# Retention on one core: the products of scores and v moved ahead of the output's projection in tiles 3 to 7, the state's products behind the next qk projection, and both ends of retention reordered

## What was changed

In steps 3 to 7 own_transposed(s - 1) moves in front of out_project(s - 3), and in steps 3 to 6 state_product(s) behind the projection of q and k; VectorE's keep_state and add_state follow behind the rotation in steps 4 to 6. The transposition of the output of tile 3 moves from step 5 into step 6. The last step is a function of its own, which transposes the normalised tokens of the first half into banks 0 and ACC, with a wait for one block of the mask only. VectorE takes under_root, normalise and rest_of_tokens earlier in three steps, statistics are split over two steps, and GpSimd swaps the inverse root with residual_base of step 6.

```diff
--- before.py
+++ after.py
@@ -833,7 +833,10 @@
                 if t % NCH == NCH - 1:
                     return
                 pe.wait_ge(v_kept, 2 * (t + 1))
-                if t > 1:
+                if t >= 3:
+
+                    pe.wait_ge(oT_done, t)
+                elif t > 1:
                     pe.wait_ge(oT_done, t - 1)
                 elif t == 1:
                     pe.wait_ge(st_mul, 1)
@@ -846,9 +849,11 @@
             def own_transposed(t):
 
 
-                if t + 1 < T and (t + 1) % NCH < NCH - 1:
+                if t < 2:
                     pe.wait_ge(st_mul, states(t + 1) + 1)
-                elif t > 0:
+                elif t % NCH < NCH - 1:
+                    pe.wait_ge(st_mul, states(t) + 1)
+                if t > 0:
                     pe.wait_ge(oT_done, t)
                 for b in range(NB):
                     pe.wait_ge(att_done, NB * t + b + 1)
@@ -890,6 +895,22 @@
                                  k == 0, k == KD - 1)
                 last.then_inc(proj_done, 1)
 
+            def last_tile(s):
+
+
+                own_transposed(s - 1)
+                out_project(s - 3)
+                scores(s)
+                for k, bank in enumerate((0, ACC)):
+                    if k == 1:
+                        pe.wait_ge(att_done, NB * s + 1)
+                    for t in range(TH):
+                        pe.wait_ge(y_done, 2 * T + t + 1)
+                        last = nc.tensor.transpose(ps[:, bank, t * P:(t + 1) * P], y[:, t, k * P:(k + 1) * P], ident[:])
+                    last.then_inc(yT_done, 1)
+                numerators(s - 1)
+                out_transposed(s - 2)
+
             def retention():
 
 
@@ -900,26 +921,30 @@
                 project(0, "vg")
                 for s in range(T):
                     heads_transposed(s)
-                    state_product(s)
+                    if s == T - 1:
+                        last_tile(s)
+                        break
+                    if s == NCH + 2:
+                        out_transposed(s - 3)
+                    if s < 3:
+                        state_product(s)
+                    else:
+                        own_transposed(s - 1)
+                        out_project(s - 3)
                     if s == 1:
                         transpose_tokens(1, 1, banks=(3, 1))
+                    project(s + 1, "qk")
                     if s >= 3:
-                        out_project(s - 3)
-                    if s < T - 1:
-                        project(s + 1, "qk")
+                        state_product(s)
                     scores(s)
-                    if s >= 1:
+                    if 1 <= s < 3:
                         own_transposed(s - 1)
                     if s == 1:
                         pe.wait_ge(ylo_done, 8)
-                    if s < T - 1:
-                        project(s + 1, "vg")
-                    elif s == T - 1:
-                        pe.wait_ge(att_done, NB * (T - 1) + KD)
-                        transpose_tokens(2, 0)
+                    project(s + 1, "vg")
                     if s >= 1:
                         numerators(s - 1)
-                    if s >= 2:
+                    if s >= 2 and s != NCH + 1:
                         out_transposed(s - 2)
                 own_transposed(T - 1)
 
@@ -1215,7 +1240,7 @@
                     if s < T - 1:
                         keep_v(s + 1)
                     else:
-                        head_of_tokens(2, 0, final_w)
+                        head_of_tokens(2, 0, final_w, (0, ACC))
                     if s >= 1:
                         squares(s - 1)
 
@@ -1415,7 +1440,7 @@
                 nc.vector.tensor_tensor(o_g[:], o_n[:], sgate[:, t % KEEP, :], ALU.mult).then_inc(og_done, 1)
 
             def mlp():
-                rest_of_tokens(2, 0, final_w)
+                rest_of_tokens(2, 0, final_w, (0, ACC))
                 under_root(T - 2)
                 rest_of_output(T - 3)
                 add_output(T - 3)
@@ -1538,21 +1563,28 @@
                 moe_residual("moe0", [2, 3])
                 statistics(1, x, of_half(1), after_pairs(0))
                 for s in range(T):
+                    if s == T - 1:
+                        under_root(s - 2)
                     if s >= 3:
                         rest_of_output(s - 3)
-                    if s >= 2:
+                    if 2 <= s < T - 1:
                         under_root(s - 2)
-                    if s % NCH < NCH - 1:
+                    if s < 3:
                         keep_state(s)
                         add_state(s)
+                    if s == T - 1:
+                        normalise(2, of_half(0), z, rms, False)
                     if s >= 3:
                         add_output(s - 3)
+                    if s == T - 2:
+                        statistics(2, z, [TH - 1], added)
+                    if s == 1:
+                        rest_of_tokens(1, 1, retn_w, (3, 1))
                     if s + 1 < T:
                         rotate(s + 1)
-                    if s == 1:
-                        rest_of_tokens(1, 1, retn_w, (3, 1))
-                    elif s == T - 1:
-                        normalise(2, of_half(0), z, rms, False)
+                    if s > 3 and s % NCH < NCH - 1:
+                        keep_state(s)
+                        add_state(s)
                     if s == 0:
                         normalise(1, of_half(1), x, rms, True)
                     mask_scores(s, 0)
@@ -1561,8 +1593,8 @@
                         scale_heads(s - 2)
                     mask_scores(s, 2)
                     mask_scores(s, 3)
-                    if s == T - 2:
-                        statistics(2, z, of_half(0), added)
+                    if s == T - 3:
+                        statistics(2, z, range(TH - 1), added)
 
 
             nc.vector.memset(cos_t[:, 0, :], 0.0).then_inc(warm_set, 1)
@@ -1730,11 +1762,14 @@
                         add_rotated(s + 1)
                     if s >= 2:
                         gate_output(s - 2)
-                    residual_base(s)
+                    if s == T - 1:
+                        residual_base(s - 1)
+                    if s == T - 2:
+                        inverse_root(2, of_half(0), "rms")
+                    else:
+                        residual_base(s)
                     if s in (2, 3):
                         rest_down(MOE + s - 2, s - 2)
-                    elif s == T - 2:
-                        inverse_root(2, of_half(0), "rms")
 
 
 
```

## The program it belongs to

```python
x = x + 0.5 * _L0_ffn_ref(_layernorm(x), ...)
x = x + _L0_attn_ref(_layernorm(x), ...)
x = x + 0.5 * _L0_ffn_ref(_layernorm(x), ...)

# _L0_attn_ref
h = rms(x, retn_norm_w)
q, k, v, g = h @ q_w, h @ k_w * scaling, h @ v_w, h @ g_w      # q, k, v split into heads
qr, kr = theta_shift(q, sin, cos), theta_shift(k, sin, cos)
qk = jnp.einsum('bhsd,bhtd->bhst', qr, kr) * mask              # causal, with a decay for each head
denom = jnp.clip(jnp.abs(jnp.sum(qk, axis=-1, keepdims=True)), 1.0, None)
o = jnp.einsum('bhst,bhtd->bhsd', qk / denom, v_h)
o = silu(g) * rms(o)                                           # rms for each head
x = residual + o @ out_w
h = rms(x, final_norm_w)
return x + gelu(h @ fc1_w + fc1_b) @ fc2_w + fc2_b
```

## Where the time went without the edit

| | before |
|---|---|
| median of 3 runs | 454.1 us (453.77 to 454.12) |
| the profiled execution: time, span | 453.78 us, 451.7 us |
| TensorE busy | 440.2 us, 97% of the span |
| VectorE busy | 282.2 us, 62% |
| ScalarE busy | 209.9 us, 46% |
| GpSimd busy | 176.0 us, 39% |
| chain of waits that ended last | PE 83%, DVE 9%, POOL 3%, issue 2%, ACT 2% |
| power to f on GpSimd (8 times) | 2917 ns each |
| granted clock of TensorE | 1.00 |

### Its profile

The page is one execution under the profiler, slowest core; times in us unless marked ns, Lnnn a source line. Parts: engine busy times, 40 slices in busy tenths (PEclk is TensorE's granted clock), DMA queues, the critical chain, the costliest instruction groups (busy, mean ns, idle before and its releaser), DMA issues.

```text
span 451.7 us, 8524 instructions
## 1 busy us (share of the span) xinstructions
PE 440.2 (97%) x2818; PEld 372.0 (82%) x2818; DVE 282.2 (62%) x534; ACT 209.9 (46%) x389; POOL 176.0 (39%) x173
## 2 busy tenths in 40 slices
PE   8999999999999999999989999999999999999997
PEld 3778888888888887678768997878888888888886
DVE  5745755555555488977786677585554555555546
ACT  4574343343354433444357676765434434434432
POOL 5225622122134225487878776550212212212210
PEclk9999999999999999999999999999999999999999
DMA  8414443345635020000001232340334335334202
GB/s 264 115 52 148 122 122 104 101 119 168 225 118 128 25 70 3 1 0 2 1 2 48 72 111 87 111 128 14 119 98 134 94 96 135 94 94 137 95 22 94
DMA packets 46667, 41.49 MB, mean 92 GB/s; under 512 B 4320, under 2 KB 37360, under 8 KB 46640
## 3 DMA queue, kind: packets, MB, share of 16 engines
q1 hardware_dynamic: 46336, 40.92, 30.5%
q10 hardware_dynamic: 304, 0.21, 0.2%
HBM read 39.94 MB, written 1.18 MB: 91 GB/s over the span
## 4 chain that ended last, share of the span: by engine, by line
PE 83%; DVE 9%; POOL 3%; issue 2%; ACT 2%; DMA 1%; POOLq 0%; DVEq 0%; ACTq 0%
PE ps L500 26%; PE ps L504 26%; PE ps L502 26%; DVE y L1250 2%; POOL f L1715 1%; DVE att L1495 1%; DVE stats L1240 1%; PE ps L825 1%; PE ps L856 1%; DVE hid L1335 1%; PE ps L532 1%; DVE yT_lo L1263 1%; DMA x<-in_x 1%; POOL rstd L1615 1%; DVE yT_lo L1265 1%
## 5 line engine op out<-in xcount | busy, mean ns | idle before, releaser
L500 PE MATMUL ps<-yT_hi,gu_hi 128*128 128x512 f32 (+1 forms) x292 | 115.8, 396 | 0.0
L504 PE MATMUL ps<-yT_lo,gu_hi 128*128 128x512 f32 (+1 forms) x292 | 114.8, 393 | 0.0
L502 PE MATMUL ps<-yT_hi,gu_lo 128*128 128x512 f32 (+1 forms) x292 | 114.8, 393 | 0.0
L1348 DVE TENSOR_TENSOR hT_lo<-hid,hT_hi 128x512 fp32r<-128x512 f32 x71 | 64.5, 908 | 69.3 <-ACT hT_hi L1054 64.4
L500 PE MATMUL ps<-d_hi,hT_hi 128*128 128x256 f32 x320 | 91.0, 284 | 0.4 <-issue 0.4
L502 PE MATMUL ps<-d_hi,hT_lo 128*128 128x256 f32 x320 | 90.5, 283 | 0.0
L504 PE MATMUL ps<-d_lo,hT_hi 128*128 128x256 f32 x320 | 90.4, 283 | 0.0
L1637 POOL TENSOR_TENSOR d_lo<-raw_d,d_hi 128x256 fp32r<-128x256 f32 x48 | 39.5, 822 | 113.9 <-ACT d_hi L971 113.8
L1629 POOL TENSOR_TENSOR gu_lo<-raw_gu,gu_hi 128x512 fp32r<-128x512 f32 x32 | 42.0, 1314 | 90.1 <-ACT gu_hi L965 88.2
L1331 DVE TENSOR_TENSOR sw<-sg,bc 128x512 f32<-128x512 f32 x63 | 45.7, 725 | 43.5 <-ACT sg L1030 43.5
L1030 ACT ACTIVATE sg<-ps 128x512 f32<-128x512 f32 x71 | 42.3, 596 | 55.8 <-PE ps L504 54.9
(11 more groups left out here) (158 smaller groups left out, 604.4 us busy)
## 6 DMA issues: line engine op xcount, KB each, us to landing
bc<-comb_T SPq DMA_DIRECT2D x64, 256.0 KB, 3.5
raw_gu<-in_Wg SPq DMA_DIRECT2D x32, 128.0 KB, 3.0
raw_gu<-in_Wu SPq DMA_DIRECT2D x32, 128.0 KB, 2.9
raw_d<-in_Wd SPq DMA_DIRECT2D x32, 128.0 KB, 2.1
raw_gu<-in_fc_w SPq DMA_DIRECT2D x16, 128.0 KB, 2.3
raw_d<-in_fc_w SPq DMA_DIRECT2D x16, 128.0 KB, 2.3
x<-in_x SPq DMA_DIRECT2D x4, 256.0 KB, 3.7
cos_t<-in_cos_t SPq DMA_DIRECT2D x4, 256.0 KB, 4.2
```

What stands on the lines that cost most here:

```text
L500: nc.tensor.matmul(dst, w_hi, m_hi, start=start, stop=False, skip_group_check=True)
L502: nc.tensor.matmul(dst, w_lo, m_hi, start=False, stop=False, skip_group_check=True)
L504: last = nc.tensor.matmul(dst, w_hi, m_lo, start=False, stop=stop, skip_group_check=True)
L1348: nc.vector.tensor_tensor(hT_lo[:, j, slot], hid[:, j], hT_hi[:, j, slot].bitcast(F32), ALU.subtract).then_inc(hlo_done, 1)
```

## A guess before measuring

In retention TensorE, never long idle, was taken as the bound, with arithmetic unchanged. Waits of 2.6 us removed and 2.8 us added, less a little for buffers, summed to about zero: 454.0 us, range 452.0 to 455.8.

## Timing with the edit

Slower: a run takes 0.55% more time than it did.

| | before | after |
|---|---|---|
| median | 454.11 us (453.77 to 454.24) | 456.5 us (455.87 to 457.26) |
| ratio, 95% interval | | 1.0055 (1.0043 to 1.0067) |
| the profiled execution: time, span | 453.78 us, 451.7 us | 457.26 us, 455.1 us |
| TensorE busy | 440.2 us | 440.6 us |

The change made the kernel 2.4 us slower by the medians.

What follows compares the result with a forecast made beforehand.

Steps and rivals of the forecast that it cites:

- What is removed: TensorE's waits in retention at tile 0, tile 1, ahead of o_g's transposition and at the last tile: 2.6 us less in sum.
- The wait for the low part of the transposed tokens in step 1: TensorE's 1.0 us wait for yT_lo at tile 1 shrinks, remainders going ahead of the rotation; counted as 0.6 us.
- the wait ahead of the projection of tile 0's output: TensorE's wait for aT_lo there, to be covered by own products of about 1.0 us; counted as 0.5 us.
- the one ahead of a transposition of the gated output: TensorE's wait ahead of the transposition of o_g, 0.4 us, was to go.
- the last tile: Transpositions no longer wait 1.0 us for the mask, but GpSimd's path and o_n bound the numerators; 1.1 us gained, aT_lo included.
- Where the new wait would be: Numerators of tiles 3 to 6: 1.0 us of own products no longer precede them, and state operations precede masks and o_n.
- Its size: New waits of 0.5, 0.5, 0.9 and 0.9 us for tiles 3 to 6, 2.8 us, less a little taken up by buffers.
- The way to slower that it named: In retention, late o_n also holds o_g, aT_lo and the next tile's masks, each tile waiting twice: 456.0 us; slower 0.27.

## Looking back

### Why the prediction was wrong

The prediction was no change, 454.0 us, from 2.6 us of TensorE's waits removed and 2.8 us added; 456.5 us were measured, outside its range. Point by point:

- What is removed: right, nearly in each term. The wait for the low part of the transposed tokens in step 1 was put at 0.6 us, and steps 1 and 2 became 0.51 us shorter; the wait ahead of the projection of tile 0's output was put at 0.5 us and took 0.49 before, the one ahead of a transposition of the gated output 0.4 and 0.36, and both are gone; the last tile was put at 1.1 us and gave 1.11. Together 2.5 us. The reordered ends alone, with steps 3 to 6 as before, brought the last numerators 1.55 us forward.
- Where the new wait would be: right. The numerators now wait for o_n, VectorE's scaled heads, in steps 3 to 6, because the products of scores and v no longer fill the time between scores and numerators, and in steps 4 to 6 the state operations (keeping the state, in steps 5 and 6 adding it too) stand in front of the masks.
- Its size: this step failed. Waits of 0.5, 0.5, 0.9 and 0.9 us were forecast for the tiles of steps 3 to 6, 2.8 us; 0.33, 0.53, 1.52 and 1.52 us were measured, with 0.32 us for aT_lo (the low part of the transposed output) in step 6 on top, 4.2 us. The prediction carried the 0.44 us of adding the state from its old place to the new one. In the new place the addition takes 1.28 us in steps 5 and 6, since it starts while GpSimd adds the halves of the rotation, 1.29 us, out of SBUF. With that sum held back the added waits came to 0.33, 0.52, 0.68, 0.68 and 0.32 us, 2.5 us, near the forecast.
- The way to slower that it named, o_n's lateness holding the output, its low part and the next masks so that each tile waits twice, was not seen: only one tile waited a second time, the 0.32 us. There VectorE was at the statistics that the change had moved ahead of aT_lo; with steps 3 to 7 changed and the ends, statistics among them, as before, that wait was gone from step 6.

The main cause of the measured slowdown is therefore VectorE's state operations on the path from the projection of q and k through rotation and masks to o_n, the addition among them lengthened from 0.44 to 1.28 us by the collision with GpSimd's sum in two steps. Two runs show it. With the state operations moved behind the last mask, all else as changed, the waits in steps 4 to 6 fell from 0.53, 1.52 and 1.52 to 0.18 us each, the last numerators of retention began 2.0 us earlier, counted from step 1, and the kernel took 454.11 us, 2.4 us less than the change. With GpSimd's sum held until the state was added, the addition took 0.44 us again, the waits in steps 5 and 6 fell from 1.52 to 0.68 us, the last numerators began 1.65 us earlier, and the kernel took 454.76 us, 1.7 us less: twice the 0.84 us that the addition had lost. Of the 3.43 us that steps 3 to 6 had lost, 1.22 us stayed with the state operations behind the last mask, so the cause named is most of the loss in retention and not all of it.

The Trainium skill, page "SBUF — State Buffer", section "Who interferes with whom", says that a VectorE instruction with two inputs in SBUF contends with a GpSimd instruction that reads SBUF, and that one with at most one such input, outside its two-port modes, doesn't. Beside GpSimd's sum the traces agree: the addition of the state, both inputs in SBUF, took 1.28 us beside the sum and 0.44 us without it, while two masks together, which read PSUM and one tile of SBUF, took 1.28 us beside the sum and without it. Beside GpSimd's power the measurement differs from that sentence, and decides: the power reads two tiles of SBUF, and the addition still took 0.44 us.

The old place had not warned of the collision. There the addition ran beside that power, as this row of the kernel before shows for step 6 (the addition began at 221.85 and took 0.44 us):

```profile
221.53 2.92 POOL L1715 TENSOR_TENSOR f<-f_in,nhalf 128x16 f32<-128x16 f32 x1 [1.59 <-DVE f_in L1526]
```

The profiled execution of the change has a span 3.4 us longer than before. Retention and the program's start explain 2.06 us of it; the other 1.34 us lie behind retention and follow a transfer of MLP weights that landed in 4.03 us where before none in that stretch took over 2.9. The profile of the reordered ends alone has such a transfer too, and 211.8 us from the numerators of the last tile to the end; the kernel before and the other three runs have none, and 210.65 to 210.70 us. What makes it late is open; it was not tried.

### What to carry to other kernels

An operation's time belongs to its place: before it is carried to a new one, look in the timeline at what GpSimd does there, and whether both inputs lie in SBUF. A busy share of 62% for VectorE does not say that work can move freely: put on the path between two products, 1.71 us of state operations cost TensorE 1.34 us of wait in each of steps 5 and 6, against the same operations behind the last mask. Read the slack of such a path from the two rows at its end, the last result and the product that reads it.

### What the runs showed of the hardware

- GpSimd's power over 16 elements in each partition, 2.92 us, did not hold VectorE's addition, 0.44 us beside it in steps 2, 5 and 6 of the kernel before; its sum over 512 elements, 1.29 us, did, to 1.28 us. So not each GpSimd instruction that reads SBUF holds VectorE for its length.
- Three idle times of TensorE, 1.54, 1.52 and 2.10 us within 18 us, were followed by a granted clock of 0.50 from 238 to 240 us in the run with steps 3 to 7 changed and the ends as before. In the change itself, with 1.52, 0.32, 1.52 and 0.36 us in the same stretch, the clock stayed at 1.00.
